# Transformer units: maxima's transpose, last weighted group and projection issued ahead of the up-projection, and a one-element Gelu after the last exponentials

## Chip, cores and metric

The kernel runs on one core of one Trainium2 chip, as one launch. The metric is the device time of that core in microseconds, lower is better. Data is float32 throughout; some tiles are read by TensorE as float32r.

## What is computed

A small tower over 8 sequences of 256 tokens with 192 features: token embedding with one post-norm block, eight pre-norm transformer layers, a channel attention with a top-2 mixture of experts, one more attention block and a layer of four experts. The change touches the eight transformer layers alone (cut):

```python
def _msa(xn, qw, qb, kw, kb, vw, vb):
    xh = xn.reshape(xn.shape[0], xn.shape[1], H, DH)       # H = 12 heads, DH = 16
    q = jnp.einsum('bshd,hed->bshe', xh, qw) + qb
    k = jnp.einsum('bshd,hed->bshe', xh, kw) + kb
    v = jnp.einsum('bshd,hed->bshe', xh, vw) + vb
    scores = jnp.einsum('bshe,bthe->bhst', q, k) / jnp.sqrt(jnp.float32(DH))
    attn = jax.nn.softmax(scores, axis=-1)
    out = jnp.einsum('bhst,bthd->bshd', attn, v)
    return out.reshape(xn.shape[0], xn.shape[1], D)

for l in range(L):                                         # L = 8
    out = out + _msa(_layernorm(out, ln1_g[l], ln1_b[l]), qw[l], ...)
    h = _layernorm(out, ln2_g[l], ln2_b[l])
    h = jax.nn.gelu(h @ w1[l].T + b1[l], approximate=False)   # 192 -> 768
    out = out + (h @ w2[l].T + b2[l])                         # 768 -> 192
```

## The kernel before

The stage `vit` works on 64 units: 8 layers times 8 sequences, one sequence of one layer each. The work is a software pipeline written out by hand. In turn `i` every engine runs its own function `unit`: scores and their maxima for unit `i`, projection and values for unit `i+1`, input norm for unit `i+2`, exponentials and weighted sums for unit `i-1`, attention output for unit `i-2`, and the two layers of the MLP for unit `i-3`. There are 67 turns; turns 3 to 62 hold every part. Each engine takes its instructions in the order in which `unit` writes them, and engines wait for one another by semaphores. SyncE issues the DMAs in its own written order.

The parts that the change moves, on TensorE:

- `scores` (line 478) makes six times scores of 48 rows for the row maxima, which VectorE reduces (943). `scores_t` (501) makes the transposed scores, six times, which ScalarE exponentiates (742).
- `max_t` (491) transposes the negated maxima into bank 2 of PSUM; ScalarE copies them out in `max_kept` (735), and SyncE writes and reads them back as extra rows. There are two halves of a unit: `max_t(i, 0)` and, a turn later, `max_t(i-1, 1)`.
- `project` (448) makes three tiles of queries and keys in bank 2; ScalarE makes their high parts (`high_parts`, 728) and VectorE the low ones (`low_parts`, 936). SyncE writes the parts to DRAM and reads them back stacked.
- `weighted` (519) makes the weighted values of one of three groups of four heads in bank 6, which ScalarE copies (`out_t`, 748).
- `mlp_up` (567) makes six chunks of 128 hidden features in banks 7 and 5 in turn; ScalarE applies Gelu in `hidden` (770). `mlp_down` is line 577.
- `input_t` (425) transposes the normed input into bank 2, and ScalarE's `input_scaled` (719) applies gain and offset with two Identity activations. `mlp_input_scaled` (761) does the same for the MLP's input, out of bank 7.

Bank 2 is shared by the transposed input, the transposed maxima and the projection. So two waits bind the order there:

```python
            def max_t(u, hf):
...
                elif vit:
                    pe.wait_ge(xn_ready, 2 * upto(u + 3))
```

With `u = i - 1` this is the end of `input_scaled(i + 1)`, the last two activations on ScalarE ahead of the MLP's hidden chunks. And `project(i + 1, (0, 1))` waits with `mt_ready` for the copy of `max_t(i - 1, 1)`.

ScalarE has one set of function tables active at a time. The compiler puts a load (`ACT_TABLE_LOAD`) ahead of the first Gelu after an Exp and the first Exp after a Gelu. Identity and Copy run here under either.

On SyncE, turn `b == 2` of each layer but the first loads the MLP's weights (line 259); ahead of them it waits for the last `hidden` chunk of the layer before, and behind them stands the write of the next unit's query and key parts.

Of the kernel before, what the change touches and what calls it, by code (L numbers as in the profile page):

```python
# [18 lines left out]
ACT = mybir.ActivationFunctionType  # L19
# [4 lines left out]
P = 128  # L24
# [73 lines left out]
def wait_from(eng, sem, n):  # L98

    if isinstance(n, int) and n < 1:  # L100
        return
    eng.wait_ge(sem, n)
# [27 lines left out]
def attention_stage(nc, name, kind, h, x, wd, cst, cb, scratch, mscratch):  # L130
# [11 lines left out]
    vit, tok, l1 = kind == "vit", kind == "tok", kind == "l1"  # L142
# [5 lines left out]
    with ExitStack() as ctx:  # L148
        def sb(n, shape, dt=F32):
            return ctx.enter_context(nc.sbuf_tensor(f"{name}_{n}", shape, dt))  # L150
# [36 lines left out]
        r1, r2 = sb("r1", [P, T, D]), sb("r2", [P, T, D])  # L187
        yb = sb("yb", [P, T, D])
        hid = sb("hid", [P, FC, S])

        ln_loaded, w_loaded, wm_loaded = sem("ln1_loaded"), sem("attn_weights_loaded"), sem("mlp_weights_loaded")
        w2_loaded, b2_loaded = sem("mlp_out_weights_loaded"), sem("mlp_out_bias_loaded")
# [49 lines left out]
        def loads_of(u, n):  # L242

            return (u // B + 1) * n if layers > 1 else n

        def upto(n):

            return min(n, N) if isinstance(n, int) else n
# [170 lines left out]
        def _(pe):  # L419
# [86 lines left out]
            def weighted(u, c, g):  # L506

                pe.wait_ge(p_ready, u * H + 4 * g + 4)
                if g == 0:
                    pe.wait_ge(v_ready, upto(u + 2))  # L510
                    wait_from(pe, att_ready, u)
                if g > 0:
                    pe.wait_ge(oT_ready, u * GROUPS + g)
                if g == 2:
                    pe.wait_ge(v_ready, upto(u + 3))
                for t in range(T):
                    for j in range(4):
                        hd = 4 * g + j
                        last = mm(ps[32 * j:32 * j + 32, 6, 0:S], va[:, c, t, hd, :], pt[:, hd, t, :],  # L519
                                  start=(t == 0), stop=(t == T - 1), skip_group_check=True)  # L520
                last.then_inc(pv_done, 1)
# [27 lines left out]
            def mlp_input_t(u):  # L549

                pe.wait_ge(xhat2_ready, u + 1)
                if tok:
                    wait_from(pe, y_read, u)
                transposes(xh2, 7 if vit else 5).then_inc(xT2_done, 1)

            def mlp_up(u, chunks):

                if 0 in chunks:
                    pe.wait_ge(wm_loaded, loads_of(u, NM))
                    pe.wait_ge(xn2_ready, 2 * u + 2)  # L560
                for m in chunks:
                    if m == 1:
                        wait_from(pe, y_read, u)
                    if m >= 2:
                        pe.wait_ge(h_ready, u * FC + m - 1)
                    for c, k in FULL:
                        last = mm(ps[:, 5 + 2 * ((m + 1) % 2), 0:S], w1[:, c, m * P:(m + 1) * P], xn2[:, c, :],  # L567
                                  start=(c == 0), stop=(c == 1))
                    last.then_inc(h_done, 1)
# [12 lines left out]
            def unit(i, c, c1, c2, now, nxt, later, back1, back2, back3):  # L582

                if now:
                    scores(i, c, 0)
                if back1:
                    scores_t(i - 1, c1, 0)
                if back3:
                    mlp_up(i - 3, (0,))
                if back1:  # L590
                    max_t(i - 1, 1)
                if back3:
                    mlp_up(i - 3, (1,))
                if nxt:
                    project(i + 1, (0, 1))
                if back2:
                    weighted(i - 2, c2, 2)
                if back3:
                    mlp_up(i - 3, (2,))
                if now:  # L600
                    scores(i, c, 1)
                if nxt:
                    project(i + 1, (2,))
                if back3:
                    mlp_up(i - 3, (3, 4))
                if now:
                    scores(i, c, 2)
                if back3:
                    mlp_up(i - 3, (5,))
                if back2:  # L610
                    output_t(i - 2)
                if now:
                    max_t(i, 0)
                    scores(i, c, 3)
                if back3:
                    mlp_down(i - 3, 0)
                if back1:
                    scores_t(i - 1, c1, 1)
                if back3:
                    mlp_down(i - 3, 1, range(0, 3))  # L620
                if back1:
                    scores_t(i - 1, c1, 2)
                    weighted(i - 1, c1, 0)
                if now:
                    scores(i, c, 4)
                if back1:
                    scores_t(i - 1, c1, 3)
                if back3:
                    mlp_down(i - 3, 1, range(3, FC))
                if back1:  # L630
                    scores_t(i - 1, c1, 4)
                    weighted(i - 1, c1, 1)
                if now:
                    scores(i, c, 5)
                if back1:
                    scores_t(i - 1, c1, 5)
                if nxt:
                    values(i + 1)
                if back2:
                    mlp_input_t(i - 2)  # L640
                if later:
                    input_t(i + 2)
# [64 lines left out]
        def _(act):  # L707
            go = nc.scalar.activation
# [14 lines left out]
            def high_parts(u, tiles):  # L723

                wait_from(act, parts_out, 32 * u)
                act.wait_ge(proj_done, u * TILES_QK + tiles[-1] + 1)
                for m in tiles:
                    go(cq[:, 0, m, :], ps[:, 2, (m % 2) * S:(m % 2 + 1) * S], ACT.Identity,  # L728
                       bias=bias_of(u, m)).then_inc(hi_ready, 1)
# [7 lines left out]
            def exps(u, p):  # L737
                for a in range(2):
                    hd = 2 * p + a
                    act.wait_ge(st_done, u * H + hd + 1)  # L740
                    wait_from(act, pv_done, u * GROUPS + hd // 4 - GROUPS + 1)
                    go(pt[:, hd, :, :].rearrange("p t s -> p (t s)"), ps[:, 3 + a, :], ACT.Exp,  # L742
                       scale=SCALE).then_inc(p_ready, 1)

            def out_t(u, g):
                act.wait_ge(pv_done, u * GROUPS + g + 1)
                wait_from(act, ot_done, u)
                go(ot[:, g, :], ps[:, 6, 0:S], ACT.Copy).then_inc(oT_ready, 1)
# [16 lines left out]
            def hidden(u, chunks):  # L765
                if 0 in chunks:
                    wait_from(act, y_done, u)
                for m in chunks:
                    act.wait_ge(h_done, u * FC + m + 1)
                    go(hid[:, m, :], ps[:, 5 + 2 * ((m + 1) % 2), 0:S], ACT.Relu if tok else ACT.Gelu,  # L770
                       bias=b1[:, m:m + 1]).then_inc(h_ready, 1)

            def unit(i, now, nxt, back1, back2, back3):

                if nxt:
                    input_scaled(i + 1)
                if back3:
                    hidden(i - 3, (0,))
                if back1:
                    max_kept(i - 1, 1)  # L780
                if back3:
                    hidden(i - 3, (1,))
                if nxt:
                    high_parts(i + 1, (0, 1))
                if back2:
                    out_t(i - 2, 2)
                if back3:
                    hidden(i - 3, (2,))
                if nxt:
                    high_parts(i + 1, (2,))  # L790
                if back3:
                    hidden(i - 3, (3, 4, 5))
                if back1:
                    exps(i - 1, 0)
                if now:
                    max_kept(i, 0)
                if back1:
                    exps(i - 1, 1)
                    exps(i - 1, 2)
                    out_t(i - 1, 0)  # L800
                    exps(i - 1, 3)
                    exps(i - 1, 4)
                    out_t(i - 1, 1)
                    exps(i - 1, 5)
                if back2:
                    mlp_input_scaled(i - 2)

# [55 lines left out]
        def _(dve):  # L863
            v = nc.vector
# [238 lines left out]
                        mlp_normed(i - 3)  # L1103

            v.memset(xn[D2:P, 1, :], 0.0)
            if mlp:
                v.memset(xn2[D2:P, 1, :], 0.0)
            if proj:
# [1117 lines left out]
```

## Time and profile before

| | before |
| --- | --- |
| median of 3 runs | 3071.64 us (3065.32 to 3074.74) |
| the profiled execution's own time | 3067.77 us |
| its span in the trace | 3066.0 us |
| mean granted TensorE clock | 0.893 of full |
| TensorE, ScalarE, VectorE, GpSimd busy | 81%, 48%, 50%, 17% |

The span is the time in the trace from the first instruction to the last; the execution's own time has 1.8 us around it. The transformer stage lies between about 440 and 2075 us of the span. "PE" is TensorE's matmuls, "PEld" its weight loads, which overlap the matmuls, "ACT" ScalarE, "DVE" VectorE, "SPq" the DMAs that SyncE issues. A float32 matmul appears as two records, so that an up-projection chunk (two matmuls) is x4 in the trace and x2 in the order of the program.

### The profile page before, as it was taken

Reading aid. Unit: us, or ns where it says so; the run is one execution under the profiler, and the core shown is the slowest. Engines: PE = TensorE matmul, PEld = TensorE weight load, DVE = VectorE, ACT = ScalarE, POOL = GpSimd, SP = SyncE. Lnnn points to the kernel's source line nnn. Section 1 sums busy time; section 2 is a strip of 40 time slices with the busy share of each in tenths; the row PEclk is TensorE's granted clock in tenths of the full one; section 3 lists DMA queues with packets and bytes.
Section 4 is the critical chain, followed back from the end, with each engine's and each line's share of the span. In section 5 each row is a group of like instructions: output and inputs, shape, how many; then the busy total and the mean of one; then the engine's idle time right before and its main releaser. Section 6 shows DMA issues by size and latency. Waiting matters only on the chain. (4 is left out here: it accounts for less than half of the span.)

```text
span 3066.0 us, 59174 instructions
## 1 busy us (share of the span) xinstructions
PE 2480.6 (81%) x17304; PEld 1891.0 (62%) x17304; DVE 1522.3 (50%) x4205; ACT 1464.8 (48%) x2997; POOL 528.0 (17%) x2089
## 2 busy tenths in 40 slices
PE   1677727999999999999999999985558926768998
PEld 1455524666666666666666666662347914548998
DVE  2455445665665656656566565623234444443222
ACT  0233303666666666666666666652213402433442
POOL 2011111222222222222222222220000000000000
PEclk8788855999999999999999999997758957778999
DMA  5322014344444444344433444400104323312000
GB/s 88 79 54 54 2 44 87 81 96 98 97 87 94 86 98 87 85 107 96 96 84 83 98 94 101 87 10 18 37 3 174 136 41 79 78 30 78 0 0 21
DMA packets 254757, 219.99 MB, mean 72 GB/s; under 512 B 73648, under 2 KB 246704, under 8 KB 254640
## 3 DMA queue, kind: packets, MB, share of 16 engines
q1 hardware_dynamic: 248880, 217.07, 30.7%
q0 software_dynamic: 768, 1.57, 0.4%
q8 instruction: 45, 0.74, 0.1%
q10 hardware_dynamic: 4992, 0.02, 0.1%
q14 instruction: 72, 0.59, 0.1%
HBM read 150.53 MB, written 68.03 MB: 71 GB/s over the span
## 5 line engine op out<-in xcount | busy, mean ns | idle before, releaser
L943 DVE TENSOR_REDUCE vit_mx<-vit_ps 128x4 f32<-128x1024 f32 x384 | 470.3, 1225 | 366.9 <-PE vit_ps L478 366.6
L742 ACT ACTIVATE vit_pt<-vit_ps 128x512 f32<-128x512 f32 x768 | 417.0, 595 | 178.7 <-PE vit_ps L501 177.9
L567 PE MATMUL vit_ps<-vit_xn,vit_w 128*128 128x256 f32 x1536 | 410.4, 400 | 8.0 <-ACT vit_xn L761 4.3
L567 PEld LDWEIGHTS vit_ps<-vit_xn,vit_w 128*128 128x128 f32 x1536 | 278.6, 195 | 85.9 <-issue 38.1
L577 PE MATMUL vit_ps<-vit_w,vit_hid 128*128 128x192 f32 x1536 | 299.9, 339 | 0.6 <-ACT vit_hid L770 0.6
L770 ACT ACTIVATE vit_hid<-vit_ps,vit_b 128x256 f32<-128x256 f32 x384 | 180.8, 471 | 190.0 <-PE vit_ps L567 189.2
L577 PEld LDWEIGHTS vit_ps<-vit_w,vit_hid 128*128 128x128 f32 x1536 | 244.4, 189 | 25.8 <-ACT vit_hid L770 1.0
L478 PE MATMUL vit_ps<-vit_ks,vit_qs 48*128 48x256 f32 x1536 | 199.6, 339 | 42.6 <-DMA vit_ks<-query_key_parts 39.2
L478 PEld LDWEIGHTS vit_ps<-vit_ks,vit_qs 48*128 48x128 f32 x1536 | 118.6, 191 | 163.0 <-issue 142.0
L519 PE MATMUL vit_ps<-vit_pt,vit_va 128*32 128x256 f32 x3072 | 209.7, 391 | 0.0
L501 PE MATMUL vit_ps<-vit_qs,vit_ks 64*128 64x256 f32 x1536 | 188.8, 310 | 2.9 <-ACT vit_pt L742 2.9
L936 DVE SCALAR_TENSOR_TENSOR vit_cq<-vit_ps,vit_cb,vit_cq 128x256 fp32r<-128x256 f32 x192 | 87.0, 481 | 197.1 <-ACT vit_cq L728 190.1
L81 POOL TENSOR_TENSOR vit_rt<-vit_rt 128x2 f32<-128x2 f32 x384 | 74.3, 193 | 532.0 <-DVE vit_rt L883 511.8
L1933 ACT ACTIVATE ex_hid<-ex_ps,ex_b 128x256 f32<-128x256 f32 x192 | 91.2, 475 | 151.9 <-PE ex_ps L1879 151.9
L501 PEld LDWEIGHTS vit_ps<-vit_qs,vit_ks 64*128 64x128 f32 x1536 | 131.4, 191 | 47.3 <-issue 28.5
L448 PE MATMUL vit_ps<-vit_xn,vit_wc 128*128 128x256 f32 x384 | 122.7, 431 | 41.3 <-ACT vit_mt L735 35.6
L385 POOL TENSOR_TENSOR x_stream<-x_stream,vit_att 128x384 f32 (+1 forms) x64 | 64.3, 1005 | 449.0 <-DVE vit_att L968 449.0
L728 ACT ACTIVATE vit_cq<-vit_ps,vit_cb 128x256 fp32r<-128x256 f32 x192 | 84.1, 472 | 116.2 <-PE vit_ps L448 116.2
L1892 PE MATMUL ex_ps<-ex_w,ex_hid 128*128 128x192 f32 x768 | 129.8, 326 | 0.0
L519 PEld LDWEIGHTS vit_ps<-vit_pt,vit_va 128*32 128x32 f32 x3072 | 81.0, 110 | 73.7 <-issue 24.7
L1892 PEld LDWEIGHTS ex_ps<-ex_w,ex_hid 128*128 128x128 f32 x768 | 124.2, 190 | 0.0
L1879 PE MATMUL ex_ps<-ex_x_hi,ex_w_hi 128*128 128x256 f32 x384 | 120.0, 313 | 3.6 <-DVE ex_w_lo L1965 3.6
(366 smaller groups left out, 4548.8 us busy)
## 6 DMA issues: line engine op xcount, KB each, us to landing
query_key_parts<-vit_cq SPq DMA_DIRECT2D x128, 384.0 KB, 2.8
vit_qs<-query_key_parts SPq DMA_DIRECT2D x384, 96.0 KB, 3.0
vit_ks<-query_key_parts SPq DMA_DIRECT2D x384, 96.0 KB, 3.6
moe_w<-in_moe_w_dram SPq DMA_DIRECT2D x16, 768.0 KB, 4.4
moe_w<-in_moe_w_dram SPq DMA_DIRECT2D x16, 576.0 KB, 5.0
query_key_parts<-tok_cq SPq DMA_DIRECT2D x16, 384.0 KB, 3.0
vit_w<-in_vit_w_dram SPq DMA_DIRECT2D x8, 768.0 KB, 4.1
query_key_parts<-l_cq SPq DMA_DIRECT2D x16, 384.0 KB, 2.8
```

Of the source, the lines that this page charges most:

```text
L448: last = mm(out, wc[:, 0, m, :], xn[:, m % 2, :], start=True, stop=True)
L478: last = mm(ps[:, a, t * S:(t + 1) * S], qs[r:r + MROW, c, p, t * P:(t + 1) * P], ks[r:r + MROW, c, k_slot(p), :], start=True, stop=True)
L501: last = mm(ps[:, 3 + a, t * S:(t + 1) * S], ks[r:r + SLOT, c, k_slot(p), t * P:(t + 1) * P], qs[r:r + SLOT, c, p, :], start=True, stop=True)
L519: last = mm(ps[32 * j:32 * j + 32, 6, 0:S], va[:, c, t, hd, :], pt[:, hd, t, :], start=(t == 0), stop=(t == T - 1), skip_group_check=True)
L567: last = mm(ps[:, 5 + 2 * ((m + 1) % 2), 0:S], w1[:, c, m * P:(m + 1) * P], xn2[:, c, :], start=(c == 0), stop=(c == 1))
L577: last = mm(ps[:, 5, t * D:(t + 1) * D], hid[:, m, t * P:(t + 1) * P], w2[:, m, :], start=(m == 0), stop=(m == FC - 1))
L742: go(pt[:, hd, :, :].rearrange("p t s -> p (t s)"), ps[:, 3 + a, :], ACT.Exp, scale=SCALE).then_inc(p_ready, 1)
L770: go(hid[:, m, :], ps[:, 5 + 2 * ((m + 1) % 2), 0:S], ACT.Relu if tok else ACT.Gelu, bias=b1[:, m:m + 1]).then_inc(h_ready, 1)
L943: v.tensor_reduce(mx[:, p // HALF, p % HALF, :], ps[:, 0:2, :].rearrange("p a (t s) -> p (a t) s", t=T), AX.X, ALU.max).then_inc(mx_done, 1)
L1879: last = mm(ps[:, q % 2, 0:S], w[0:k, c, q * P:(q + 1) * P], xp[0:k, c, :], start=(c == 0 and n_pass == 0), stop=(c == 1 and n_pass == 2))
L1892: last = mm(ps[:, 2 + 2 * (j % 2) + t, 0:D], hid[:, j % 2, q, t * P:(t + 1) * P], w[:, q, :], start=(q == 0), stop=(q == FC - 1))
L1933: go(hid[:, j % 2, q, :], ps[:, q % 2, 0:S], func, bias=bias).then_inc(h_read, 1)
```

## The change

The order of one turn is changed on TensorE and on ScalarE. On TensorE `max_t(i - 1, 1)`, `weighted(i - 2, c2, 2)` and `project(i + 1, (0, 1))` now stand directly behind the first transposed scores, ahead of the up-projection's chunks 0 and 1; chunk 2 moves behind the second scores and the projection's last tile. ScalarE's list follows. Behind the last exponentials of a turn, ahead of `mlp_input_scaled`, ScalarE gets one more activation: a Gelu of one element a partition on a tile `gelu_set`, which VectorE sets to zero once.

```diff
@@ TensorE, unit
-                if back3:
-                    mlp_up(i - 3, (0,))
-                if back1:
                     max_t(i - 1, 1)
-                if back3:
-                    mlp_up(i - 3, (1,))
+                if back2:
+                    weighted(i - 2, c2, 2)
                 if nxt:
                     project(i + 1, (0, 1))
-                if back2:
-                    weighted(i - 2, c2, 2)
                 if back3:
-                    mlp_up(i - 3, (2,))
+                    mlp_up(i - 3, (0, 1))
                 if now:
                     scores(i, c, 1)
                 if nxt:
                     project(i + 1, (2,))
                 if back3:
-                    mlp_up(i - 3, (3, 4))
+                    mlp_up(i - 3, (2, 3, 4))
@@ ScalarE, unit
-                if back3:
-                    hidden(i - 3, (0,))
                 if back1:
                     max_kept(i - 1, 1)
-                if back3:
-                    hidden(i - 3, (1,))
+                if back2:
+                    out_t(i - 2, 2)
                 if nxt:
                     high_parts(i + 1, (0, 1))
-                if back2:
-                    out_t(i - 2, 2)
+                if back3:
+                    hidden(i - 3, (0, 1))
+                if nxt:
+                    high_parts(i + 1, (2,))
                 if back3:
                     hidden(i - 3, (2,))
-                if nxt:
-                    high_parts(i + 1, (2,))
@@
                     exps(i - 1, 5)
+                go(gelu_set[:, :], gelu_set[:, :], ACT.Gelu)
                 if back2:
                     mlp_input_scaled(i - 2)
@@ VectorE, once
+            if vit:
+                v.memset(gelu_set[:, :], 0.0)
```

The first place is TensorE's list at the start of a turn in the loop, before (478 scores, 501 transposed scores, 567 up-projection, 491 maxima's transpose, 448 projection, 519 weighted group):

```order
L478 MATMUL vit_ps<-vit_ks,vit_qs 128x256 x4
L501 MATMUL vit_ps<-vit_qs,vit_ks 128x256 x4
L567 MATMUL vit_ps<-vit_xn,vit_w 128x256 x2
L491 MATMUL vit_ps<-ident,vit_nm 128x128
L567 MATMUL vit_ps<-vit_xn,vit_w 128x256 x2
L448 MATMUL vit_ps<-vit_xn,vit_wc 128x256 x2
L519 MATMUL vit_ps<-vit_pt,vit_va 32x256 x8
L567 MATMUL vit_ps<-vit_xn,vit_w 128x256 x2
L478 MATMUL vit_ps<-vit_ks,vit_qs 128x256 x4
L448 MATMUL vit_ps<-vit_xn,vit_wc 128x256
L567 MATMUL vit_ps<-vit_xn,vit_w 128x256 x4
L478 MATMUL vit_ps<-vit_ks,vit_qs 128x256 x4
```

The same place in the changed kernel, whose lines of TensorE stand one further down:

```order
L479 MATMUL vit_ps<-vit_ks,vit_qs 128x256 x4
L502 MATMUL vit_ps<-vit_qs,vit_ks 128x256 x4
L492 MATMUL vit_ps<-ident,vit_nm 128x128
L520 MATMUL vit_ps<-vit_pt,vit_va 32x256 x8
L449 MATMUL vit_ps<-vit_xn,vit_wc 128x256 x2
L568 MATMUL vit_ps<-vit_xn,vit_w 128x256 x4
L479 MATMUL vit_ps<-vit_ks,vit_qs 128x256 x4
L449 MATMUL vit_ps<-vit_xn,vit_wc 128x256
L568 MATMUL vit_ps<-vit_xn,vit_w 128x256 x6
L479 MATMUL vit_ps<-vit_ks,vit_qs 128x256 x4
```

The transpose of the maxima now follows the transposed scores with nothing between them, and three chunks stand behind the second scores where two stood.

The second place is ScalarE's list around the load of the Gelu table. Before, it stands behind the turn's first Identity pair, ahead of the first hidden chunk and of the copy of the maxima (735):

```order
L770 ACT_TABLE_LOAD
L770 ACTIVATE vit_hid<-vit_ps,vit_b 128x256
L733 ISA
L102 ISA
L735 ACTIVATE vit_mt<-vit_ps 24x128
```

In the changed kernel it stands behind the last exponentials of the turn before (738), ahead of both Identity pairs (757, 715) and of the copy (731); the branch is the end of the pieces written out ahead of the loop:

```order
L738 ACTIVATE vit_pt<-vit_ps 128x512 x2
L799 ACT_TABLE_LOAD
L799 ACTIVATE vit_gelu<-vit_gelu 128x1
L757 ACTIVATE vit_xn<-vit_ps,vit_ln 128x256
L757 ACTIVATE vit_xn<-vit_ps,vit_ln 64x256
L111 UNCONDITIONAL_BRANCH
L111 ISA
L710 REGISTER_ALU
L715 ACTIVATE vit_xn<-vit_ps,vit_ln 128x256
L715 ACTIVATE vit_xn<-vit_ps,vit_ln 64x256
```

So the load moved ahead by four Identity activations, and one small activation came with it.

## Rows read from the trace of the kernel before

**Rows 1.** The page's first part: busy time of each engine over the whole span.
```profile
PE 2480.6 (81%) x17304; PEld 1891.0 (62%) x17304; DVE 1522.3 (50%) x4205; ACT 1464.8 (48%) x2997; POOL 528.0 (17%) x2089
```

**Rows 2.** Stretches: start:end, length, busy us of each engine, granted clock, DMA share, GB/s.
```profile
1241.11:1264.96 23.85, 22.81 (x176) 16.52 (x174) 15.12 (x44) 16.42 (x33) 6.68 (x26) 1.00 0.39 85
...
1316.00:1324.00 8.00, 7.82 (x46) 5.44 (x47) 3.30 (x13) 2.77 (x7) 2.34 (x12) 0.79 0.20 71
...
2140.00:2150.00 10.00, 8.03 (x34) 4.61 (x34) 2.97 (x13) 4.01 (x13) 0.00 (x0) 1.00 0.04 14
```

**Rows 3.** TensorE in time order, one turn: start, length, line, count, [idle before <-releaser].
```profile
1340.54 0.50 PE L478 MATMUL vit_ps<-vit_ks,vit_qs 48*128 48x256 f32 x4
1340.88 0.40 PE L501 MATMUL vit_ps<-vit_qs,vit_ks 64*128 64x256 f32 x4
1341.34 1.13 PE L567 MATMUL vit_ps<-vit_xn,vit_w 128*128 128x256 f32 x4
1342.31 0.27 PE L491 MATMUL vit_ps<-ident,vit_nm 128*128 128x128 f32 x1
1342.42 1.03 PE L567 MATMUL vit_ps<-vit_xn,vit_w 128*128 128x256 f32 x4
1344.18 1.13 PE L448 MATMUL vit_ps<-vit_xn,vit_wc 128*128 128x256 f32 x4 [0.73 <-ACT vit_mt L735]
1345.24 1.07 PE L519 MATMUL vit_ps<-vit_pt,vit_va 128*32 128x256 f32 x16
1346.24 1.13 PE L567 MATMUL vit_ps<-vit_xn,vit_w 128*128 128x256 f32 x4
1347.30 0.51 PE L478 MATMUL vit_ps<-vit_ks,vit_qs 48*128 48x256 f32 x4
...
1348.28 1.89 PE L567 MATMUL vit_ps<-vit_xn,vit_w 128*128 128x256 f32 x8
1350.10 0.51 PE L478 MATMUL vit_ps<-vit_ks,vit_qs 48*128 48x256 f32 x4
...
1364.37 0.50 PE L478 MATMUL vit_ps<-vit_ks,vit_qs 48*128 48x256 f32 x4
```

**Rows 4.** ScalarE in time order at the start of the same turn.
```profile
1338.73 1.09 ACT L742 ACTIVATE vit_pt<-vit_ps 128x512 f32<-128x512 f32 x2 [0.25 <-PE vit_ps L501]
1340.27 1.01 ACT L761 ACTIVATE vit_xn<-vit_ps,vit_ln 128x256 f32<-128x256 f32 x2 [0.46 <-PE vit_ps L425]
1341.19 1.01 ACT L719 ACTIVATE vit_xn<-vit_ps,vit_ln 128x256 f32<-128x256 f32 x2
1342.21 1.28 ACT L770 ACT_TABLE_LOAD   x1
1343.51 0.47 ACT L770 ACTIVATE vit_hid<-vit_ps,vit_b 128x256 f32<-128x256 f32 x1
1343.88 0.25 ACT L735 ACTIVATE vit_mt<-vit_ps 24x128 f32<-24x128 f32 x1
1344.04 0.45 ACT L770 ACTIVATE vit_hid<-vit_ps,vit_b 128x256 f32<-128x256 f32 x1
```

**Rows 5.** Who waited for line 735, the copy of the maxima: us, times.
```profile
  PE vit_ps L448: 35.6, 50
```

**Rows 6.** ScalarE in time order at a layer's start, one turn ahead of rows 4.
```profile
1312.61 1.01 ACT L719 ACTIVATE vit_xn<-vit_ps,vit_ln 128x256 f32<-128x256 f32 x2
```

**Rows 7.** TensorE in time order at a layer's start.
```profile
1316.18 0.50 PE L478 MATMUL vit_ps<-vit_ks,vit_qs 48*128 48x256 f32 x4 [4.15 <-DMA vit_ks<-query_key_parts]
```

**Rows 8.** Waits of SyncE's DMA queue from 1200 to 1400 us: in total, times, longest.
```profile
SPq L259 <- ACT vit_hid L770: 5.1, 1, 5.1
```

**Rows 9.** The page's costliest groups: scores; busy, mean ns, idle before, releasers.
```profile
L478 PE MATMUL vit_ps<-vit_ks,vit_qs 48*128 48x256 f32 x1536 | 199.6, 339 | 42.6 <-DMA vit_ks<-query_key_parts 39.2
```

**Rows 10.** Groups by line and form on ScalarE: the smallest activations.
```profile
L735 ACT ACTIVATE vit_mt<-vit_ps 24x128 f32<-24x128 f32 x128 | 32.3, 252 | 10.6 <-PE vit_ps L491 10.6
...
L1371 ACT ACTIVATE ca_wt<-ca_ps 64x64 f32<-64x64 f32 x8 | 1.6, 204 | 0.0
```

**Rows 11.** TensorE in time order, channel attention: the same wait twice running.
```profile
2140.47 2.85 PE L1301 MATMUL ca_ps<-ca_w,ca_xn 128*128 128x384 f32 x8 [1.89 <-ACT ca_xn L1355]
...
2150.85 2.85 PE L1301 MATMUL ca_ps<-ca_w,ca_xn 128*128 128x384 f32 x8 [1.89 <-ACT ca_xn L1355]
```

More of the change, by code:

```diff
@@ L189, in attention_stage @@
         hid = sb("hid", [P, FC, S])
+        gelu_set = sb("gelu_set", [P, 1])
         ln_loaded, w_loaded, wm_loaded = sem("ln1_loaded"), sem("attn_weights_loaded"), sem("mlp_weights_loaded")
```

## The prediction

> **What bounds the kernel now.** I read the page's busy times first, then one layer unit on TensorE in order of time, the same stretch on ScalarE, and last the stretches that are not like it. TensorE is busy 81% of the span and no other engine over 50% [rows 1]. The change touches only the transformer stage: 64 units in 67 turns, of which turns 3 to 62 (60 of them) hold every part. In a whole turn TensorE has 22.81 us of matmuls in 23.85 us, at full clock [rows 2]. From the first scores of one turn to the first scores of the next are 23.83 us (1340.54 to 1364.37) [rows 3]. So each of these turns is bound by TensorE, and what moves the end is only how long TensorE waits.
>
> In such a turn there is one wait worth naming: 0.73 us ahead of the projection (line 448), ended by the copy of the transposed maxima (line 735) [rows 3]. It falls in 50 turns and sums to 35.6 us [rows 5]. ScalarE shows why: after the two Identity pairs (761, 719) it loads the Gelu table (1342.21, 1.28 us), then does the first hidden chunk, and only then the copy (1343.88, 0.25 us); the projection starts 0.05 us after the copy's end [rows 3, 4].
>
> Seven turns, those at a layer's start, are longer: the two marks of ScalarE are 28.58 us apart (1312.61 to 1341.19) [rows 4, 6]. There TensorE waits 4.15 us for a read of the key parts [rows 7], because SyncE's weight load, which stands ahead of the write of those parts, waits 5.1 us for the last hidden chunk [rows 8]. The key reads of the whole stage cost 39.2 us [rows 9].
>
> **The change part by part.** I call the maxima's transpose M, the last weighted group W, the projection's two tiles J, an up-projection chunk U. TensorE did U0, M, U1, J, W, U2, scores 1, last tile, U3, U4. It will do M, W, J, U0, U1, scores 1, last tile, U2, U3, U4. Nothing is removed.
>
> *The load.* ScalarE runs its list in order, so the one-element Gelu and its load come after the last exponentials, which end at 1338.73 + 1.09 = 1339.82 [rows 4]. Load from 1339.83 to 1341.11, at 1.28 us. The Gelu starts 0.02 us later, as the hidden chunk did (1343.49 to 1343.51). A one-element activation has no row. The nearest are 204 ns for 64 elements and 252 ns for 128 [rows 10]; less the 0.09 us by which an activation overlaps the next (1343.88 + 0.25 against 1344.04), that is 0.11 at most; I take 0.1, bounds 0.05 and 0.2. So the first Identity starts at 1341.23 instead of 1340.27, 0.96 us later: of the 1.40 us only 0.46 is covered by ScalarE's idle time there [rows 4]. The second pair ends at 1342.20 + 0.96 = 1343.16.
>
> The Trainium skill, "ScalarE: Activation LUTs", section "What ACT_TABLE_LOAD costs", puts a switch of table sets at about 2.66 us, 1.28 us of load and 1.38 us of drain. Here the load starts 0.01 us after the activation ahead of it and the next starts 0.02 us after it [rows 4], so I count 1.28; by the page's figure the sum below would be 53 x 1.38 = 73 us more.
>
> *M ahead of U0.* M waits until the second Identity pair has read bank 2. Before, U0 stood ahead of M and hid this: M started at 1342.31, just after the pair's end at 1342.20. Now TensorE comes to M when the transposed scores end, 1340.88 + 0.40 = 1341.28, and finds the pair ending at 1343.16. M starts at 1343.21, a wait of about 1.95 us in each turn. Of it about 0.96 us comes from M's new place and 0.96 us from the load. Queued behind M on TensorE is everything; W and J, which wait for nothing else, cannot pass it.
>
> *What is saved.* Copy of the maxima: M 1343.21 + 0.27, copy 0.25, ready near 1343.8; J comes later, so the 0.73 us goes. U0 also stops waiting for its own input: it started 0.46 us after the transposed scores where these start 0.34 us after the scores (0.12 us).
>
> *The sum for a turn, two ways.* First along TensorE's list [rows 3]: M at 1343.21; W after 0.11 (M to U1) or up to 0.25, I take 0.15: 1343.36; W takes 1.00 (1345.24 to 1346.24): J 1344.36; J takes 1.06: U0 1345.42; two chunks in a row take 1.82 (1348.28 to 1350.10) up to 1.97 (0.91 + 1.06), I take 1.85: scores 1 at 1347.27, before 1347.30. Behind it stands one chunk more than before, 0.91 to 0.97: 0.93. Together +0.90 us. With all lower bounds 0.76, with all upper ones 1.26. Second by waits: 23.83 - 0.73 - 0.12 + 1.95 + 0.04 = 24.97, +1.14. I take +1.0, a turn of 24.85 us.
>
> *What lies beside.* The wait happens in 53 turns (60 less 7); in the 7 at a layer's start the 4.15 us wait for keys comes first, and ScalarE is through by then (1312.61 + 1.01 plus about 0.96 is ahead of 1316.18) [rows 6, 7]. Their own wait stays: the last hidden chunk U5, which SyncE waits for, keeps its distance to the next turn's first scores. Small key waits at a layer's end are under the new wait. The write and read of the maxima's second half moves by under 0.5 us and is needed only at the fourth transposed scores. The high parts need J, which stands 0.2 us later in the turn. Chunks U2 to U4 need the copies of U0 to U2, one chunk apart as before. Turns 1 and 2 take a second load each and perhaps 1 us each; the last three lose the load that stood ahead of their first hidden chunk, 1 us back. I count +1.
>
> *Total.* 3066.0 + 53 x 1.0 + 1 = 3120, plus the 1.8 us that the profiled execution's own time has over its span: 3122. Its own 3067.8 lies 4 us under the median of the runs shown, inside their 9 us spread. By the bounds: 53 x 0.76 = 40 and 53 x 1.26 = 67, 3108 to 3136.
>
> **Rivals.**
> *A: no wait at M, faster.* If the second Identity pair ended before TensorE gets to M, the 0.85 us that goes (0.73 + 0.12) would be the whole effect: 53 x 0.85 = 45 us, 3024. It decides at a wait of 0.85 us at M: the pair would have to end at 1342.1, a little earlier than it does now, with a load of 1.28 us ahead of it and only 0.46 us idle. Against it is ScalarE's order; for it only that the last exponentials might have slack that the view does not show. Chance 0.05.
> *B: the load costs nothing, no change.* If the load ran in ScalarE's idle time entirely, M would wait only the 0.96 us of its new place, against 0.85 saved: 53 x 0.1 = 5 us, 3074. Or the new Gelu could fail to bring the load forward. The built order shows the load directly ahead of it, and no row shows a load beside an activation. Chance 0.06.
> *C: the load holds ScalarE about twice its row.* Then M waits 1.28 us more: 53 x 1.28 = 68, 3190. The load of the unit shown has 0.02 us behind it, which speaks against it [rows 4]. This is the case for the page's drain. Chance 0.04.
> *D: TensorE's clock falls in the new wait.* After the 4.15 us wait the granted clock is 0.79 of full in the next 8 us, so partly the lower level [rows 2], and the turn costs 28.58 where 23.83 - 0.85 + 4.15 = 27.13 would do: 1.45 us more. In 53 turns 77 us: 3199. Against: in another stage TensorE waits 1.89 us every 10.38 us [rows 11] and the clock stays at 1.00 throughout [rows 2]. Chance 0.05.
>
> **How the numbers follow.** My case has 0.80, the predicted time is its 3122, its own range 3108 to 3136. For 8 in 10 over all cases I widen that range to what smaller errors of the count of turns or a partial loss of clock would give, 3098 to 3150, without reaching C or D. A measurement of this kernel tells 0.3%, some 9 us, from no change. Faster holds A, 0.05; same holds B, 0.06; slower the rest, 0.89.
>
> **What the changed profile would show.** On TensorE, M directly behind the first transposed scores with an idle time near 1.9 us ended by the Identity pair of line 715, in 53 turns, some 100 us in all. No wait of the projection for the copy of the maxima. The Gelu load starting within 0.05 us of the last exponential's end, the first Identity about 1.0 us later in the turn. Turns of 24.7 to 25.1 us at clock 1.00, seven of about 28.5. The prediction is wrong if M's idle time is well under 0.9 us, if the clock of a steady turn is under 1.00, if the projection or scores 1 wait for something new, or if the seven turns change by more than 1 us each.

## The result and the profile after

| | before | changed |
| --- | --- | --- |
| median | 3071.64 us (3 runs, 3065.32 to 3074.74) | 3166.07 us (4 runs, 3163.97 to 3166.80) |
| ratio | 1 | 1.031 (95% interval 1.0289 to 1.0331) |
| profiled execution, own time and span | 3067.77 and 3066.0 us | 3165.38 and 3163.6 us |
| steady turn | 23.83 us | 24.7 and 26.4 us, mixed |

A fourth run of the kernel before, 3234.40 us, fell in a slower state that the chip shows whatever the kernel, and is left out here and in the ratios.

The change makes the kernel 3.1% slower. I had forecast slower, 3122 us, in a range that ended at 3150. The profiled executions are 97.6 us apart; the forecast had 54. Of the 97.6 us, 88.8 lie in turns 3 to 62 of the transformer stage.

The busy times of the whole span, the row that answers to [rows 1]:

```profile
PE 2514.9 (79%) x17304; PEld 1930.9 (61%) x17304; DVE 1521.3 (48%) x4206; ACT 1485.6 (47%) x3068; POOL 527.9 (17%) x2089
```

TensorE is busy 34 us more with the same 17304 matmuls: part of the loss is not waiting, the matmuls themselves run longer. TensorE in order of time shows both parts, in two turns one behind the other (the rows that answer to [rows 3]; lines 479, 492, 502, 520 and 568 are 478, 491, 501, 519 and 567 of before, and 449 is 448):

```profile
1310.44 0.50 PE L479 MATMUL vit_ps<-vit_ks,vit_qs 48*128 48x256 f32 x4
1310.78 0.40 PE L502 MATMUL vit_ps<-vit_qs,vit_ks 64*128 64x256 f32 x4
1313.09 0.33 PE L492 MATMUL vit_ps<-ident,vit_nm 128*128 128x128 f32 x1 [1.91 <-ACT vit_xn L715]
1313.39 1.07 PE L520 MATMUL vit_ps<-vit_pt,vit_va 128*32 128x256 f32 x16
1314.40 1.86 PE L449 MATMUL vit_ps<-vit_xn,vit_wc 128*128 128x256 f32 x4
1316.05 2.89 PE L568 MATMUL vit_ps<-vit_xn,vit_w 128*128 128x256 f32 x8
1318.87 0.50 PE L479 MATMUL vit_ps<-vit_ks,vit_qs 48*128 48x256 f32 x4
...
1336.79 0.50 PE L479 MATMUL vit_ps<-vit_ks,vit_qs 48*128 48x256 f32 x4
1337.13 0.39 PE L502 MATMUL vit_ps<-vit_qs,vit_ks 64*128 64x256 f32 x4
1339.44 0.33 PE L492 MATMUL vit_ps<-ident,vit_nm 128*128 128x128 f32 x1 [1.92 <-ACT vit_xn L715]
1339.70 1.07 PE L520 MATMUL vit_ps<-vit_pt,vit_va 128*32 128x256 f32 x16
1340.70 1.13 PE L449 MATMUL vit_ps<-vit_xn,vit_wc 128*128 128x256 f32 x4
1341.67 1.89 PE L568 MATMUL vit_ps<-vit_xn,vit_w 128*128 128x256 f32 x8
1343.49 0.50 PE L479 MATMUL vit_ps<-vit_ks,vit_qs 48*128 48x256 f32 x4
```

The wait ahead of the maxima's transpose M is the same in both, 1.91 and 1.92 us. But in the first turn the projection J takes 1.86 us and the two chunks 2.89 us; in the second they take 1.13 and 1.89. The stretches name the reason (start:end, length, busy us of PE, PEld, DVE, ACT, POOL, granted clock, DMA share, GB/s):

```profile
1314.00:1317.50 3.50, 3.50 (x19) 2.46 (x9) 0.06 (x1) 1.22 (x3) 2.01 (x11) 0.59 0.03 8
...
1341.00:1345.00 4.00, 3.98 (x21) 3.08 (x21) 1.84 (x3) 2.07 (x6) 1.55 (x8) 1.00 0.03 6
```

From 1314.0 to 1317.5 the granted clock is 0.59 of full, so mostly the lower of the two levels, 1.2 GHz. TensorE is busy throughout, and J and the two chunks take 4.75 us for what takes 3.02 in the next turn, where the same stretch is at 1.00. By steady turns I mean here and below the 46 of turns 3 to 62 that stand neither at a layer's start nor directly behind one. Of these, 27 are more than 1.1 us over the others: they last 26.36 us on average, the others 24.72.

ScalarE in the first of these turns, the rows that answer to [rows 4]:

```profile
1308.63 1.08 ACT L738 ACTIVATE vit_pt<-vit_ps 128x512 f32<-128x512 f32 x2 [0.25 <-PE vit_ps L502]
1309.73 1.28 ACT L799 ACT_TABLE_LOAD   x1
1311.02 0.20 ACT L799 ACTIVATE vit_gelu<-vit_gelu 128x1 f32<-128x1 f32 x1
1311.13 1.00 ACT L757 ACTIVATE vit_xn<-vit_ps,vit_ln 128x256 f32<-128x256 f32 x2
1312.03 1.00 ACT L715 ACTIVATE vit_xn<-vit_ps,vit_ln 128x256 f32<-128x256 f32 x2
1313.54 0.27 ACT L731 ACTIVATE vit_mt<-vit_ps 24x128 f32<-24x128 f32 x1 [0.51 <-PE vit_ps L492]
```

The load takes 1.28 us and starts 0.02 us after the exponentials, the one-element Gelu 0.01 us after the load, the Identity pair 0.11 us after the Gelu's start. No drain is seen on either side, so the 2.66 us for a switch that the Trainium skill gives ("ScalarE: Activation LUTs", section "What ACT_TABLE_LOAD costs") is not what this kernel pays. Of the projection's waits for the maxima's copy, 35.6 us before [rows 5], a single one of 0.4 us is left. M waits for that pair's end over the whole stage as this row says (who waited for line 715: us, times):

```profile
  PE vit_ps L492: 101.0, 54
```

### The profile page after: what moved, and what is told of

Its sections match the earlier page's. It is cut to its first block and busy times, and to the rows that moved or that the text cites. A ratio compares the mean times of both kernels' runs of the same rounds, so it can differ in the third digit from the quotient of the medians.

```text
span 3163.6 us, 59246 instructions
## 1 busy us (share of the span) xinstructions
PE 2514.9 (79%) x17304; PEld 1930.9 (61%) x17304; DVE 1521.3 (48%) x4206; ACT 1485.6 (47%) x3068; POOL 527.9 (17%) x2089
## 5 line engine op out<-in xcount | busy, mean ns | idle before, releaser
L568 PE MATMUL vit_ps<-vit_xn,vit_w 128*128 128x256 f32 x1536 | 390.6, 400 | 3.7 <-ACT vit_xn L757 3.7
L568 PEld LDWEIGHTS vit_ps<-vit_xn,vit_w 128*128 128x128 f32 x1536 | 302.6, 203 | 63.3 <-issue 5.3
L520 PE MATMUL vit_ps<-vit_pt,vit_va 128*32 128x256 f32 x3072 | 220.6, 407 | 0.6 <-ACT vit_pt L738 0.3
L449 PE MATMUL vit_ps<-vit_xn,vit_wc 128*128 128x256 f32 x384 | 146.9, 502 | 7.9 <-DVE vit_cq L931 5.7
L492 PE MATMUL vit_ps<-ident,vit_nm 128*128 128x128 f32 x128 | 43.3, 338 | 121.1 <-ACT vit_xn L715 101.0
```

The costliest lines, as they stand in the source:

```text
L449: last = mm(out, wc[:, 0, m, :], xn[:, m % 2, :], start=True, stop=True)
```

## The experiments

All runs are compared with runs of the kernel before on the same chip. "Turns that lose clock" are steady turns more than 1.1 us over the shorter turns of the same kernel, counted in its one profiled execution. "A steady turn" is the median of those that lose none. The kernels fill_long, fill_between, fill_same and u0_wait_long have two runs each, the others 4 to 10. In all of them M is the maxima's transpose, W the last weighted group, J the projection's first two tiles, U0 to U5 the up-projection's chunks.

**reorder_only.** The new order without the one-element Gelu.

```diff
                     exps(i - 1, 5)
-                go(gelu_set[:, :], gelu_set[:, :], ACT.Gelu)
                 if back2:
                     mlp_input_scaled(i - 2)
```

> The changed order on TensorE and ScalarE, without the one-element Gelu, so that the table load stands ahead of the first hidden chunk again. Theory 1 (two waits add up ahead of the maxima's transpose M, 0.96 us from its place and 0.96 us from the load, and the clock falls only behind the long one): the wait at M is about 0.95 us, the clock of a steady turn 1.00, a steady turn 23.7 to 23.9 us, the time 3060 to 3080 us. Rival 2 (the place of M is what costs, and the clock falls with any wait there): turns of 25.4 us alternate with turns of 23.8, and the time is near 3115.

Measured: 3086.68 us, ratio 1.0039 (1.0023 to 1.0055). Over the stage's steady part M waits 50.6 us in 53 turns, 0.95 us each (waits of TensorE: total, times, longest):

```profile
PE vit_ps L492 <- ACT vit_xn L715: 50.6, 53, 1.1
```

A steady turn is 24.02 us, none loses clock. The wait is that of theory 1, and rival 2 falls; the turn is 0.1 us over the range of theory 1, and the time 7 us over. Half of the changed kernel's wait is M's new place, and it alone costs little.

**gelu_only.** The order of before with the one-element Gelu behind the last exponentials: the same line as above, added to the kernel before.

> The order of before, with the one-element Gelu behind the last exponentials. Theory 1: the up-projection's first chunk waits 1.0 us for its input in place of 0.1, the projection's wait of 0.73 us for the copy of the maxima goes, a steady turn is 23.8 to 24.1 us at clock 1.00, the time 3065 to 3085 us. Rival 2 (the load itself costs its full 1.28 us wherever it stands ahead of the Identity pairs): 3110 us or more.

Measured: 3086.13 us, ratio 1.0038 (1.0017 to 1.0058). U0 waits 0.97 us, the wait of J for the maxima's copy is gone, a steady turn is 23.79 us and none loses clock:

```profile
PE vit_ps L568 <- ACT vit_xn L762: 51.2, 53, 1.5
```

So the load moved ahead costs 0.97 us at one place and gives 0.7 back at another. The 60 full turns sum to 1466.0 us, against 1466.3 before, so the 13 us by which its median is slower lie elsewhere. The profiled executions are 9.9 us apart. The part from turn 63 to the channel attention's first projection is 6.4 us longer (U0 waits 3.8 us more in the last turns, and behind its wait of 2.01 us at 2023.54 the granted clock is 0.63 over 4 us), and the channel attention, whose code is the same, is 7.5 us longer, for a reason that is told below. The rest of the span gives 4 us back. Each half of the change costs 0.4%, the two together 3.1%.

**w_first.** The changed kernel with W ahead of M.

```diff
                 if back1:
                     scores_t(i - 1, c1, 0)
-                    max_t(i - 1, 1)
                 if back2:
                     weighted(i - 2, c2, 2)
+                if back1:
+                    max_t(i - 1, 1)
```

> The changed kernel, with the weighted group W ahead of the maxima's transpose M on TensorE (and its copy ahead of the maxima's on ScalarE). The load stays where the change put it. Theory 1: W fills 1.0 us of the wait, M waits 0.9 us, the clock stays 1.00, a steady turn is 23.6 to 23.9 us and the time 3050 to 3075 us. Rival 2 (the clock falls with any wait at this place, whatever its length): half of the turns keep 1.6 us more and the time is near 3115.

Measured: 3117.93 us, ratio 1.0134 (1.011 to 1.0159). Neither number of theory 1 was right, though the wait was; the time is near the 3115 of rival 2, but not for its reason, as no steady turn loses clock. In TensorE's list M waits 0.92 us, but now J stands directly behind it and waits for the maxima's copy again:

```profile
1261.88 0.33 PE L492 MATMUL vit_ps<-ident,vit_nm 128*128 128x128 f32 x1 [0.92 <-ACT vit_xn L716]
1262.65 1.13 PE L449 MATMUL vit_ps<-vit_xn,vit_wc 128*128 128x256 f32 x4 [0.44 <-ACT vit_mt L732]
```

I had left that second wait out. A steady turn is 24.23 us at clock 1.00 (24.72 less 1.0, and 0.44 back). The seven turns directly behind a layer's start take 27.0 us where they took 24.8, 16 us in all: behind their key wait the clock stays low longer (from 1335 to 1346 it is 0.53). Channel attention takes 7.6 us more, as in gelu_only.

**dense_behind.** The changed kernel with M, U0, U1, W, J in place of M, W, J, U0, U1.

```diff
                     max_t(i - 1, 1)
+                if back3:
+                    mlp_up(i - 3, (0, 1))
                 if back2:
                     weighted(i - 2, c2, 2)
                 if nxt:
                     project(i + 1, (0, 1))
-                if back3:
-                    mlp_up(i - 3, (0, 1))
```

> The changed kernel with W and the projection J moved behind the up-projection's chunks 0 and 1: the wait of 1.9 us at M stays, but 128 x 128 chunks follow it in place of W, whose matmuls write 32 columns. Theory 3 (what surrounds the wait decides whether the clock falls): J also has more room, turns stay at clock 1.00, 24.7 us each, and the time is near 3115 us. Rival 4 (the length of the wait decides alone): about half of the turns stay at 26.3 us and the time is 3155 to 3170.

Measured: 3267.86 us, ratio 1.0626 (1.0601 to 1.065). Both forecasts of the time missed, and it says little on the two theories, for I had made another wait: the last tile now comes so soon behind J that it waits 1.74 us for VectorE's low parts. But the list shows that the clock falls with 128 x 128 chunks directly behind the wait too, where eight records take 3.46 us in place of 1.89, at a granted clock of 0.61; 21 of its 46 steady turns lose clock:

```profile
1255.18 0.47 PE L492 MATMUL vit_ps<-ident,vit_nm 128*128 128x128 f32 x1 [1.92 <-ACT vit_xn L715]
1255.45 3.46 PE L568 MATMUL vit_ps<-vit_xn,vit_w 128*128 128x256 f32 x8
...
1263.14 0.70 PE L449 MATMUL vit_ps<-vit_xn,vit_wc 128*128 128x256 f32 x2 [1.74 <-DVE vit_cq L931]
```

**fill_long, fill_between, fill_same.** The changed kernel with a Copy of 1100, 1400 or 1690 elements in place of the Gelu, on a zeroed tile of that width. A Copy loads no table, so the load goes back ahead of U0's Gelu and the length of the wait can be set.

```diff
-        gelu_set = sb("gelu_set", [P, 1])
+        gelu_set = sb("gelu_set", [P, 1100])
...
-                go(gelu_set[:, :], gelu_set[:, :], ACT.Gelu)
+                go(gelu_set[:, :], gelu_set[:, :], ACT.Copy)
```

> The changed kernel with the one-element Gelu replaced by a Copy of 1100 elements, which needs no table load: the load goes back ahead of the first hidden chunk, and ScalarE is held about 1.0 us ahead of the Identity pairs. Theory 1 (only the length of the wait matters, not what makes it): M waits 1.7 to 2.0 us, a third or more of the steady turns keep 1.6 us more, and the time is 3140 to 3180. Rival 5 (a table load itself does something to the clock): M waits as long, all steady turns stay near 24.9 us at clock 1.00, and the time is near 3125.

> The same with 1400 elements: M waits 1.6 to 1.7 us. With 1.40 us no steady turn lost clock and with 1.89 us about half did. Theory 1: some steady turns lose clock, between 0 and 25, and the time is 3115 to 3155 us; it bounds the length from one side more. Rival 5: none, 3120.

> The changed kernel with a Copy of 1690 elements in place of the one-element Gelu, 590 elements more than in the run before it, so that M waits as long as in the changed kernel, with no table load ahead of the wait. Theory 1 (the length of the wait decides): M waits 1.85 to 1.95 us, 25 to 35 of the 53 steady turns keep 1.6 us more than 24.9 us, and the time is 3160 to 3190. Rival 5 (the load takes part): every steady turn is at clock 1.00 and 24.9 us, the time near 3130.

Measured: 3108.24 us (ratio 1.0109, 1.0028 to 1.0189), 3156.75 us (1.0277, 1.0248 to 1.0307) and 3187.60 us (1.0378, 1.0348 to 1.0408). In the first the wait came out shorter than I had set it, 1.40 us, and so its time lies outside both forecasts: the Copy takes 1.12 us and overlaps the exponentials ahead by 0.12 us and the Identity behind by 0.11. The waits of TensorE in the three kernels:

```profile
PE vit_ps L492 <- ACT vit_xn L715: 72.6, 52, 1.5
```

```profile
PE vit_ps L492 <- ACT vit_xn L715: 80.3, 49, 1.7
```

```profile
PE vit_ps L492 <- ACT vit_xn L715: 94.2, 50, 1.9
```

Waits of 1.40, 1.64 and 1.89 us in most turns; turns that lose clock 0 (a steady turn of 24.44 us), 19 and 24. For fill_same theory 1 had 25 to 35, and the time of fill_between is 2 us over its range. Rival 5 falls all the same: without a table load ahead of the wait the clock falls about as often as with it, 24 times against 27.

**u0_wait_long.** The order of before with a Gelu of 1120 elements in place of one, ahead of the Identity pairs.

> The order of before with a Gelu of 1120 elements behind the last exponentials: the chunk U0 waits about 1.9 us, and 128 x 128 chunks follow it at once, no group of 32 columns and no second wait near it. Rival 4 (the length alone decides): 15 to 35 steady turns keep 1.6 us more, the time is 3150 to 3190. Theory 3 (the light matmuls behind the wait take part): fewer than 5 turns do, every steady turn is 24.7 to 24.9 us, and the time is 3115 to 3135.

Measured: 3172.78 us, ratio 1.033 (1.0299 to 1.036). U0 waits 92.4 us in 50 turns, 1.94 or 2.03 us in most, and 20 turns lose clock. One of them, where the second chunk and J run long:

```profile
1213.28 1.10 PE L568 MATMUL vit_ps<-vit_xn,vit_w 128*128 128x256 f32 x4 [2.04 <-ACT vit_xn L762]
1214.22 0.27 PE L492 MATMUL vit_ps<-ident,vit_nm 128*128 128x128 f32 x1
1214.33 1.80 PE L568 MATMUL vit_ps<-vit_xn,vit_w 128*128 128x256 f32 x4
1215.92 1.91 PE L449 MATMUL vit_ps<-vit_xn,vit_wc 128*128 128x256 f32 x4
```

Theory 3 falls: the old order loses clock as well, once its wait is as long. In this stage the falls come with the length of the wait, and not with its place, with what fills ScalarE or with what TensorE does behind it. The length does not say which turn falls.

| kernel | the wait in most turns, us | steady turns (of 46) that lose clock |
| --- | --- | --- |
| reorder_only, at M | 0.97 | 0 |
| gelu_only, at U0 | 1.00 to 1.10 | 0 |
| fill_long, at M | 1.40 | 0 |
| fill_between, at M | 1.64 | 19 |
| fill_same, at M | 1.89 | 24 |
| changed, at M | 1.91 | 27 |
| dense_behind, at M, and 1.74 later | 1.91 | 21 |
| u0_wait_long, at U0 | 1.94 to 2.04 | 20 |

**best_order and best_order_sp.** An order in which neither wait is left, and the same with one move on SyncE.

```diff
@@ TensorE, against the changed kernel
                     scores_t(i - 1, c1, 0)
-                    max_t(i - 1, 1)
                 if back2:
                     weighted(i - 2, c2, 2)
+                if back1:
+                    max_t(i - 1, 1)
+                if back3:
+                    mlp_up(i - 3, (0,))
                 if nxt:
                     project(i + 1, (0, 1))
                 if back3:
-                    mlp_up(i - 3, (0, 1))
+                    mlp_up(i - 3, (1,))
                 if now:
                     scores(i, c, 1)
+                if back3:
+                    mlp_up(i - 3, (2,))
                 if nxt:
                     project(i + 1, (2,))
                 if back3:
-                    mlp_up(i - 3, (2, 3, 4))
+                    mlp_up(i - 3, (3, 4))
@@ ScalarE: out_t(i-2, 2), max_kept(i-1, 1), the one-element Gelu, hidden 0,
@@ high parts 0 and 1, hidden 1 and 2, high part 2, hidden 3 to 5
@@ SyncE, best_order_sp alone
-                if not first and b == 2:
-                    sp.wait_ge(h_ready, l * B * FC)
-                    load(sp, mlp_loads, l, wm_loaded)
...
                     write_parts(i + 1)
+                if not first and b == 2:
+                    sp.wait_ge(h_ready, l * B * FC)
+                    load(sp, mlp_loads, l, wm_loaded)
+                if more and vit:
                     read_stacks(i + 1, (0,))
```

> An order made from what the first runs show. TensorE: scores, transposed scores, W, M, U0, J, U1, scores 1, U2, last tile, U3, U4. ScalarE: both Identity pairs, copy of W, copy of the maxima, the one-element Gelu with its load, hidden 0, high parts, hidden 1 and 2. Theory 1 (each wait at the start of a turn is a matter of who stands where, and both can be filled): no wait at M, at J or at U0 over 0.3 us, a steady turn is 22.9 to 23.2 us at clock 1.00, the time 3015 to 3040 us. Rival (TensorE meets another wait as soon as one is filled, as J did behind W and M): a steady turn stays at 23.6 us or more, 3060 us or more.

> The same order, and on SyncE the MLP weight load of a layer's third turn stands behind the write of the query and key parts, no longer ahead of it. Theory 1 (the 4 us key wait at a layer's start comes from that load's own wait for the last hidden chunk): seven key waits fall from 4.1 us to under 1.5 us, and the time is 20 to 35 us under that of the same order alone. Rival (the weights' traffic or the key read itself is what is late): under 5 us of difference.

Measured: 3024.59 us, ratio 0.9839 (0.9783 to 0.9895), and 2986.44 us, ratio 0.9716 (0.966 to 0.9771), the fastest here. A steady turn of best_order on TensorE has no wait at its start:

```profile
1242.08 0.50 PE L479 MATMUL vit_ps<-vit_ks,vit_qs 48*128 48x256 f32 x4
1242.42 0.40 PE L502 MATMUL vit_ps<-vit_qs,vit_ks 64*128 64x256 f32 x4
1242.76 1.07 PE L520 MATMUL vit_ps<-vit_pt,vit_va 128*32 128x256 f32 x16
1243.79 0.33 PE L492 MATMUL vit_ps<-ident,vit_nm 128*128 128x128 f32 x1
1244.03 1.12 PE L568 MATMUL vit_ps<-vit_xn,vit_w 128*128 128x256 f32 x4
1244.99 1.03 PE L449 MATMUL vit_ps<-vit_xn,vit_wc 128*128 128x256 f32 x4
```

W fills the time to the Identity pair's end, U0 fills the time of the copy of the maxima, and on ScalarE the table load lies between that copy and the first hidden chunk. A steady turn is 22.86 us, just under the range of theory 1, and the time is within it. With the SyncE move the time falls by 38 us, 3 more than forecast.

**before_sp.** The kernel before with the SyncE move alone.

> The kernel before with that move on SyncE alone. Theory 1: the seven long turns go from 28.6 to 24 to 25.5 us, the time to 3035 to 3050 us. Rival: as for the kernel before, 3065 to 3080 us.

Measured: 3038.86 us, ratio 0.9903 (0.9868 to 0.9937). TensorE's waits for the key parts, in the kernel before and in this one (total, times, longest):

```profile
PE vit_ps L478 <- DMA vit_ks<-query_key_parts: 32.9, 13, 4.3
```

```profile
PE vit_ps L479 <- DMA vit_ks<-query_key_parts: 6.3, 12, 0.9
```

The move takes 27 us of waits and 30 us of time; the seven long turns go from 28.0 to 24.3 us. So the reading of the seven long turns holds: the weight load's own wait for the last hidden chunk [rows 8] held back the write of the keys.

## Why the prediction was wrong

*The step that failed is the one on the clock, rival D.* I gave it 0.05 and left it out of the range. My reason was that the channel attention waits 1.89 us every 10.38 us and that the clock stays at 1.00 throughout [rows 2, 11]. The two waits of rows 11 do stay free of it, but the stage has six of that length, and in the same trace of the kernel before, the first of them is this one:

```profile
2118.00 4.54 PE L1301 MATMUL ca_ps<-ca_w,ca_xn 128*128 128x384 f32 x8 [1.89 <-ACT ca_xn L1355]
```

Its eight records take 4.54 us in place of 2.85, and the granted clock from 2118 to 2122 is 0.61. So the row that was to show a wait of this length as safe shows, read over the whole stage, that it loses clock in one case of six, which costs 1.7 us. I read two cases as all, and priced the fall only as all or nothing.

In the transformer stage of the changed kernel it comes in 27 of 46 steady turns and in one of the long ones. It costs 1.64 us each time (26.36 less 24.72; I had priced it at 1.45), 28 x 1.64 = 46 us. M waits in 52 of the 60 turns, which at 24.72 less 23.83 makes 52 x 0.89 = 46 us. The seven turns behind a layer's start, which have no such wait, are 4 us shorter together. That makes 88; the 60 turns are 88.8 us longer (1466.3 to 1555.1). The other 9 of the 97.6 us are 1.8 ahead of turn 3, 1.3 behind turn 62 and 5.6 in the channel attention. There the code is the same, yet four of the six waits of 1.89 us now lose clock where one did, as here:

```profile
2231.49 4.19 PE L1298 MATMUL ca_ps<-ca_w,ca_xn 128*128 128x384 f32 x8 [1.89 <-ACT ca_xn L1352]
```

*The load* was right: 1.28 us, the Gelu 0.11 us to the next start (I took 0.1), the first Identity 0.96 us later in the turn.

*M ahead of U0* was right: a wait of about 1.95 us was forecast, 1.91 us in the turn shown and 101.0 us in 54 waits came. reorder_only and gelu_only show its halves, 0.95 and 0.97 us.

*What is saved* was right: J waits for nothing in the steady turns of the changed kernel.

*The sum for a turn* was right where the clock stays up: the first way gave +0.90 us, the turns at full clock are +0.89. I took +1.0; the second way gave +1.14, and I did not find which of its terms is too large.

*What lies beside* was right for the waits of the seven long turns: their key waits sum to 28.7 us in the changed kernel and to 28.5 before. The turns themselves are 0.9 us longer in six cases and 2.7 in the seventh, which loses clock. Rivals A, B and C did not come about: the wait at M is there, the load costs its 1.28 us, and no more.

The runs bound the length in this stage: no steady turn falls at 0.95 to 1.1 and at 1.40 us, 19 do at 1.64, about half near 1.9. Two things make 3.1% out of two edits of 0.4%. The waits of 0.95 and 0.97 us add up, because M waits for activations that the load itself holds back, but what pays for them, the 0.73 us of J and the 0.12 of U0, can be saved only once: alone the edits make a steady turn 0.19 us longer and 0.04 shorter, together 0.89 longer. And alone each wait stays under the length at which the clock falls, together they are over it.

Why the same wait costs clock in one turn and not in the next, no run shows directly. The Trainium skill, "TensorE: Matmul & The Clock Gate", Part 1, says that the monitor's window is free-running, and that for this reason the moment of a transition depends on where in the window the first matmul lands. That a wait of one length loses clock in about half of its turns, in five kernels, and in the channel attention in one, four, five or all six cases under unchanged code, agrees with it; that it is the cause is not shown.

## What to carry to other kernels

When an edit lengthens a wait of TensorE that comes back every turn, price it twice: the wait, and the matmuls behind it at the lower clock. A row that is to show that something never happens has to be read over all its cases: here the first such wait of the same stage shows the fall. Where no row of the stage itself has a wait of that length, a clock that falls in some of the turns is a case with real weight, and the range should reach it. Two edits that are paid by the same saving are to be priced together. Before moving a table load ahead, list what then stands behind it on ScalarE; before moving a transpose ahead, see what it waits for. A filling piece of work that waits for nothing (here W and U0) belongs in front of the one that waits, and then the next wait in the list has to be looked for.

## What the runs showed of the hardware that was not expected

- A wait of 1.64 to 2.04 us in a turn of 25 us makes the granted clock fall in 19 to 27 of 46 turns, 1.40 us in none. After the fall the stretch from 1314.0 to 1317.5 was at 0.59.
- The channel attention's wait of 1.89 us every 10 to 12 us loses clock in one of six cases in the kernel before, in four in the changed kernel, in five in gelu_only and in all six in fill_same. A turn of that stage that loses clock takes 11.8 or 12.1 us in place of 10.4 in the kernel before and the changed one.
- What fills ScalarE during the wait (a table load or a Copy), and what TensorE does behind it (the weighted group or up-projection chunks), made little difference: 24 turns with the Copy and 27 with the load, 20 and 21 with the chunks behind the wait.
- A one-element activation takes 0.20 us, and the next starts 0.11 us after its start.
